# Weights, adjacency and vectors in the first stage's layouts, halves of the weights on GpSimd

### What is the reference?

```python
# x [64, 128, 128], adj [128, 128]; B, T, D = 64, 128, 128
h = relu(einsum('ts,bsh->bth', adj, x @ Wg0 + bg0))      # first stage
h = relu(einsum('ts,bsh->bth', adj, h @ Wg1 + bg1))
for p in range(1, 5):                                    # windows of p steps
    wins = h[:, :nw * p, :].reshape(B * nw, p, H)        # nw = T // p
    last = lstm_last(Wih[p-1], Whh[p-1], bih[p-1], bhh[p-1], wins)  # gates i, f, g, o
    h[:, idx, :] = last                                  # idx = arange(nw) * p + p - 1
x = layernorm(x + h)
A_norm = adj + eye(T)
deg = sum(A_norm, 0) + sum(A_norm, 1) - diagonal(A_norm)
A_hat = A_norm * rsqrt(deg)[:, None] * rsqrt(deg)[None, :]
agg = einsum('nm,bmd->bnd', A_hat, x).reshape(-1, D)
y = relu(batchnorm(agg @ W1.T + b1, g1, be1))
y = batchnorm(y @ W2.T + b2, g2, be2)
x = layernorm(x + y.reshape(x.shape))
```

### What does the change do?

The inputs are laid out before the launch: adj together with its transpose, the weights with the contracted dimension first, nine of the small vectors stacked as the columns of one array. They are loaded straight into the tiles that the stages use. bg1 is loaded into all 128 partitions by one transfer. GpSimd makes both halves of all seven groups of LSTM weights from the loaded tiles, and deg to the power -0.5 in place of ScalarE's square root and VectorE's reciprocal. The preparation of A_hat is taken in iterations 2 and 3. The order of the first loads, and which queue issues them, is changed too.

```diff
@@ -239,54 +237,44 @@
         AGG1, H1, Z2, H2, CELL = 0, 1, 2, 3, 5
         gate_bank = dict(zip(P1_GATES, bank))
         h2_bank, z2_bank, h1_bank, agg1_bank, spare = bank[NG:NG + 5]
-        P_ADJ, P_BG1, P_ROWS, P_W, P_HAT, P_LSTM = 1, 2, 3, 4, 5, 6
-        WEIGHTS_AT = {2: 0, 4: 1, 5: 2, 6: 3, 7: 4, 8: 5, 9: 6}
-
-        def by_gate(ap):
-            return ap.rearrange("p (g d) -> p g d", g=GATES)
-
         def load_lstm_weights(engine, n):
             p, k = GROUPS[n]
-            engine.dma_start(w_nat[n][:, :, :], (Wih, Whh)[k][p].rearrange("(g h) d -> h g d", g=GATES)).then_inc(w_in[n], 16)
-
-        VECTORS = ((ROW_BIH, bih.rearrange("p (g h) -> (p g) h", g=GATES), SKIPS * GATES),
-                   (ROW_BHH, bhh.rearrange("p (g h) -> (p g) h", g=GATES), SKIPS * GATES),
-                   *((row, v.rearrange("(n h) -> n h", n=size), size) for row, v, size in (
-                       (ROW_B1, b1, HALVES), (ROW_G1, g1, HALVES), (ROW_BE1, be1, HALVES), (ROW_BG0, bg0, 1),
-                       (ROW_B2, b2, 1), (ROW_G2, g2, 1), (ROW_BE2, be2, 1))))
-        VECTORS_BY_ACT = 4
-
-        def load_vector(engine, n, counter):
-            row, v, size = VECTORS[n]
-            engine.dma_start(rows[row:row + size, :], v).then_inc(counter, 16)
+            engine.dma_start(w_nat[n][:, :, :], (Wih, Whh)[k][p].rearrange("d (g h) -> d g h", g=GATES)).then_inc(w_in[n], 16)
 
         def sp_gnn1(sp):
             def load_x(c):
                 sp.dma_start(xs[c % SLOTS][:, :, :], x_v[:, c * NB:(c + 1) * NB, :]).then_inc(x_in[c % SLOTS], 16)
 
-            sp.dma_start(adj_sb[:, :], adj).then_inc(adj_in, 16)
+            sp.dma_start(adjT[:, :], adj[1]).then_inc(adjT_in, 16)
             load_x(0)
-            sp.dma_start(bg1_row[:, :], bg1.rearrange("(o d) -> o d", o=1)).then_inc(wg_in, 16)
-            sp.dma_start(wg0[:, :], Wg0).then_inc(wg_in, 16)
-            sp.dma_start(wg1[:, :], Wg1).then_inc(wg_in, 16)
+            sp.dma_start(wg0[:, :], Wg0).then_inc(wg0_in, 16)
             load_x(1)
+            sp.dma_start(wg1[:, :], Wg1).then_inc(wg1_in, 16)
             load_lstm_weights(sp, 0)
             for c in range(SLOTS, CHUNKS):
                 sp.wait_ge(agg1_made, c - SLOTS + 1)
                 load_x(c)
 
         def pool_gnn1(pool):
+            nc.gpsimd.memset(ones[:, :], 1.0).then_inc(ones_made, 1)
             nc.gpsimd.memset(ident[:, :], 0.0).then_inc(ident_zero, 1)
-            nc.gpsimd.memset(ones[:, :], 1.0).then_inc(ones_made, 1)
+            nc.gpsimd.memset(minus_half[:, :], -0.5).then_inc(half_made, 1)
             pool.wait_ge(ident_zero, 1)
             nc.gpsimd.affine_select(out=ident[:, :], in_=ident[:, :], compare_op=ALU.not_equal, fill=1.0, base=0,
                                     pattern=[[-1, 128]], channel_multiplier=1).then_inc(ident_made, 1)
-            for n in range(VECTORS_BY_ACT, len(VECTORS)):
-                load_vector(pool, n, rows_by_pool)
-            pool.dma_start(w1_nat[:, :, :], W1.rearrange("(n h) d -> h n d", n=HALVES)).then_inc(small_in, 16)
-            pool.dma_start(w2_nat[:, :, :], W2.rearrange("o (n h) -> o n h", n=HALVES)).then_inc(small_in, 16)
             for n in range(1, len(GROUPS)):
                 load_lstm_weights(pool, n)
+            pool.dma_start(w1T[:, :, :], W1.rearrange("d (n h) -> d n h", n=HALVES)).then_inc(small_in, 16)
+            pool.dma_start(w2T[:, :, :], W2.rearrange("(n h) o -> h n o", n=HALVES)).then_inc(small_in, 16)
+            pool.wait_ge(half_made, 1)
+            pool.wait_ge(dve_prep, 6)
+            nc.gpsimd.tensor_tensor(degs[:, 5:6], degs[:, 4:5], minus_half[:, 0:1], ALU.pow).then_inc(degs_root_out, 1)
+            for n, (p, k) in enumerate(GROUPS):
+                pool.wait_ge(w_in[n], 16)
+                nc.gpsimd.tensor_copy(w_hi[p][k][:, :, :], w_nat[n][:, :, :]).then_inc(prep_hi, 1)
+                pool.wait_ge(prep_hi, n + 1)
+                nc.gpsimd.tensor_tensor(w_lo[p][k][:, :, :], w_nat[n][:, :, :], w_hi[p][k][:, :, :].bitcast(F32),
+                                        ALU.subtract).then_inc(prep_lo, 1)
 
...
         def pe_gnn1(pe, before_last_cell):
-            def weight_group(n):
-
-                pe.wait_ge(w_in[n], 16)
-                need(pe, prep_lo, n)
-                for g in range(GATES):
-                    last = nc.tensor.transpose(spare[:, g * D:(g + 1) * D], w_nat[n][:, g, :], ident[:, :])
-                last.then_inc(prep_made, 1)
-
             def early(j):
 
                 if j == 0:
-                    pe.wait_ge(wg_in, 48)
-                    pe.wait_ge(ones_made, 1)
-                    pe.wait_ge(act_prep, 2)
-                    nc.tensor.matmul(bank[0][:, 128:256], ones[0:1, :], bg1_row[:, :], start=True, stop=True).then_inc(prep_made, 1)
-                    pe.wait_ge(rows_by_act, 16 * VECTORS_BY_ACT)
-                    pe.wait_ge(rows_by_pool, 16 * (len(VECTORS) - VECTORS_BY_ACT))
-                    nc.tensor.transpose(bank[1][:, 0:NROWS], rows[:, :], ident[0:NROWS, 0:NROWS])
-                    nc.tensor.matmul(bank[1][:, 128:256], ones[:, :], adjT[:, :], start=True, stop=True).then_inc(prep_made, 1)
+                    nc.tensor.matmul(bank[1][:, 0:T], ones[:, :], adjT[:, :], start=True, stop=True).then_inc(row_sums_made, 1)
+                    pe_busy_small(2)
+                    pe.wait_ge(wg0_in, 16)
                 if j == 1:
-                    pe_busy_small(2)
-                    pe.wait_ge(small_in, 32)
-                    for n in range(HALVES):
-                        nc.tensor.transpose(bank[2][:, n * D:(n + 1) * D], w1_nat[:, n, :], ident[:, :])
-                    for n in range(HALVES):
-                        last = nc.tensor.transpose(bank[2][:, (2 + n) * D:(3 + n) * D], w2_nat[:, n, :], ident[:, :])
-                    last.then_inc(prep_made, 1)
+                    pe.wait_ge(wg1_in, 16)
+                if j == 3:
+                    pe.wait_ge(ident_made, 1)
                     pe.wait_ge(dve_prep, 7)
-                    nc.tensor.transpose(bank[3][:, 0:T], a_half[:, :], ident[:, :]).then_inc(prep_made, 1)
-                if j == 2:
-
-                    pe.wait_ge(dve_prep, 9)
-                    pe.wait_ge(act_prep, 4)
+                    nc.tensor.transpose(bank[2][:, 0:T], a_half[:, :], ident[:, :]).then_inc(half_turned, 1)
+                if j == 4:
+                    pe.wait_ge(dve_prep, 8)
 
             pe.wait_ge(ones_made, 1)
             pe_busy_small(4)
-            pe.wait_ge(adj_in, 16)
-            pe.wait_ge(ident_made, 1)
-            nc.tensor.transpose(bank[0][:, 0:T], adj_sb[:, :], ident[:, :])
-            pe.wait_ge(dve_prep, 1)
-            nc.tensor.transpose(bank[0][:, 256:384], a_norm[:, :], ident[:, :]).then_inc(prep_made, 1)
-            pe_busy_small(2)
-            pe.wait_ge(act_prep, 1)
+            pe.wait_ge(adjT_in, 16)
 
...
                 c = at_chunk(j, CELL)
@@ -349,6 +312,8 @@
                     k = c % SLOTS
                     need(pe, p1_gates_out, c * NG)
                     pe.wait_ge(h2_lo_out, c + 1)
+                    if c == 0:
+                        pe.wait_ge(prep_lo, 1)
                     for g in P1_GATES:
                         ps = gate_bank[g][:, :]
...
                 early(j)
-                if j in WEIGHTS_AT:
-                    weight_group(WEIGHTS_AT[j])
...
         def act_gnn1(act):
-            for n in range(VECTORS_BY_ACT):
-                load_vector(act, n, rows_by_act)
-
-            def weight_group(n):
-                p, k = GROUPS[n]
-                act.wait_ge(prep_made, P_LSTM + n)
-                nc.scalar.copy(w_hi[p][k][:, :, :], by_gate(spare[:, :])).then_inc(prep_hi, 1)
-
-            def early(j):
-                if j == 0:
-                    act.wait_ge(prep_made, P_BG1)
-                    nc.scalar.copy(bg1_all[:, 0, :], bank[0][:, 128:256]).then_inc(act_prep, 1)
-                    act.wait_ge(dve_prep, 5)
-                    nc.scalar.activation(degs[:, 6:7], degs[:, 4:5], ACT.Sqrt).then_inc(degs_root_out, 1)
-                if j == 1:
-                    act.wait_ge(prep_made, P_W)
-                    nc.scalar.copy(w1T[:, :, :], bank[2][:, 0:2 * D].rearrange("p (n d) -> p n d", n=HALVES))
-                    nc.scalar.copy(w2T[:, :, :], bank[2][:, 2 * D:4 * D].rearrange("p (n d) -> p n d", n=HALVES)).then_inc(act_prep, 1)
-
-            act.wait_ge(prep_made, P_ADJ)
-            nc.scalar.copy(adjT[:, :], bank[0][:, 0:T]).then_inc(act_prep, 1)
-            nc.scalar.copy(a_normT[:, :], bank[0][:, 256:384]).then_inc(act_prep, 1)
+            act.dma_start(cols[:, :], vectors).then_inc(cols_in, 16)
+            act.dma_start(adj_sb[:, :], adj[0]).then_inc(adj_in, 16)
+            act.dma_start(bg1_all[:, 0, :], bg1.rearrange("(o d) -> o d", o=1).to_broadcast([128, D])).then_inc(bg1_in, 16)
...
                     nc.scalar.copy(agg1[:, :], agg1_bank[:, :]).then_inc(agg1_out, 1)
```

(83 more changed lines are left out.)

### Where does the old version spend its time?

One profiled execution on the slowest core, in us unless ns is written; L12 is line 12 of the kernel. 1 busy time (PEld: TensorE's weight loads), 2 busy tenths in 40 slices (PEclk: granted clock), 3 DMA queues, 4 the chain that ended last, 5 costly groups with the idle time before them and its releaser, 6 DMA issues.

```text
span 446.6 us, 6108 instructions
## 1 busy us (share of the span) xinstructions
PE 427.6 (96%) x2048; PEld 329.7 (74%) x2048; DVE 351.1 (79%) x789; ACT 308.7 (69%) x569; POOL 84.9 (19%) x159
## 2 busy tenths in 40 slices
PE   8899999997999999999999999999979999998994
PEld 7788888876878889999997888778746654444672
DVE  3369998898897779697877666999969995885885
ACT  3476667767768667675858555557789995881676
POOL 8000000000000000000000000228657730003783
PEclk9999999999999999999999999999999999999998
DMA  6411011200000000000000000011013200000355
GB/s 209 141 47 48 29 45 48 70 1 0 0 2 1 0 1 0 1 1 1 0 0 2 0 1 1 0 47 44 7 48 94 75 22 0 0 1 0 96 142 141
DMA packets 27144, 15.28 MB, mean 34 GB/s; under 512 B 1155, under 2 KB 26666, under 8 KB 27114
## 3 DMA queue, kind: packets, MB, share of 16 engines
q1 hardware_dynamic: 26306, 13.05, 10.1%
q0 software_dynamic: 736, 1.84, 1.2%
q10 hardware_dynamic: 72, 0.02, 0.0%
HBM read 10.70 MB, written 4.19 MB: 33 GB/s over the span
## 4 chain that ended last, share of the span: by engine, by line
PE 72%; ACT 13%; DVE 12%; issue 2%; POOL 0%; ACTq 0%; DVEq 0%; POOLq 0%
PE bank L578 8%; PE bank L580 8%; PE bank L579 8%; PE bank L901 6%; PE bank L590 5%; PE bank L592 5%; PE bank L591 5%; ACT hid L954 4%; PE bank L914 4%; ACT x L778 3%; PE bank L373 3%; PE bank L379 3%; PE bank L368 3%; PE bank L912 3%; PE bank L362 3%
## 5 line engine op out<-in xcount | busy, mean ns | idle before, releaser
L631 ACT ACTIVATE gate<-bank,gate_bias 128x512 f32<-128x512 f32 (+1 forms) x182 | 114.5, 668 | 50.5 <-PE bank L592 50.4
L822 POOL TENSOR_TENSOR h_sum<-H_hi,H_lo 128x512 f32<-128x512 f32 x16 | 21.5, 1348 | 280.3 <-DVE H_lo L693 273.0
L578 PE MATMUL bank<-H_hi,w_hi 128*128 128x512 f32 (+1 forms) x182 | 70.9, 390 | 2.9 <-ACT p_gate L420 1.3
L580 PE MATMUL bank<-H_hi,w_lo 128*128 128x512 f32 (+1 forms) x182 | 70.5, 387 | 0.0
L579 PE MATMUL bank<-H_lo,w_hi 128*128 128x512 f32 (+1 forms) x182 | 70.5, 387 | 0.0
L661 DVE TENSOR_TENSOR cell_in<-gate,gate 128x512 f32<-128x512 f32 (+1 forms) x32 | 21.5, 671 | 35.9 <-ACT gate L631 35.9
L590 PE MATMUL bank<-state_hi,w_hi 128*128 128x512 f32 (+1 forms) x128 | 49.0, 383 | 0.3 <-DVE state_lo L693 0.3
L592 PE MATMUL bank<-state_hi,w_lo 128*128 128x512 f32 (+1 forms) x128 | 48.8, 381 | 0.0
L591 PE MATMUL bank<-state_lo,w_hi 128*128 128x512 f32 (+1 forms) x128 | 48.7, 381 | 0.0
L637 ACT ACTIVATE cell_tanh<-cell 128x512 f32<-128x512 f32 (+1 forms) x50 | 30.5, 610 | 19.9 <-DVE cell L671 18.1
L578 PEld LDWEIGHTS bank<-H_hi,w_hi 128*128 128x128 f32 x182 | 34.2, 188 | 10.7 <-ACT p_gate L420 1.7
(11 more groups left out here) (142 smaller groups left out, 875.9 us busy)
## 6 DMA issues: line engine op xcount, KB each, us to landing
xs<-in_x_dram SPq DMA_DIRECT2D x16, 256.0 KB, 2.7
xr<-in_x_dram SPq DMA_DIRECT2D x16, 256.0 KB, 2.7
out_dram<-normed SPq DMA_DIRECT2D x16, 256.0 KB, 2.3
w_nat<-in_L_gnn_Wih_dram POOLq DMA_DIRECT2D x3, 256.0 KB, 5.1
w_nat<-in_L_gnn_Whh_dram POOLq DMA_DIRECT2D x3, 256.0 KB, 5.2
w_nat<-in_L_gnn_Wih_dram SPq DMA_DIRECT2D x1, 256.0 KB, 3.4
w_nat<-in_L_gnn_W_dram POOLq DMA_DIRECT2D x2, 128.0 KB, 3.1
wg<-in_L_gnn_Wg_dram SPq DMA_DIRECT2D x2, 64.0 KB
```

The source lines that it names most:

```text
L578: nc.tensor.matmul(ps, w_hi[p - 1][0][:, g, :], in_hi, start=True, stop=False)
L580: last = nc.tensor.matmul(ps, w_lo[p - 1][0][:, g, :], in_hi, start=False, stop=step == 0)
L631: nc.scalar.activation(gate[x][g][:, 0:n], gate_bank_of(x, g)[:, 0:n], FUNCS[g], bias=gate_bias[:, j:j + 1]).then_inc(gates_out[x], 1)
```

### How fast was the old version?

| | before |
|---|---|
| time, median of 3 runs | 447.95 us (447.81 to 449.2) |
| the profiled execution's own time | 448.55 us |
| its span in the profile | 446.6 us |
| TensorE matmul busy | 427.6 us (96%) |
| VectorE busy | 351.1 us (79%) |
| ScalarE busy | 308.7 us (69%) |
| GpSimd busy | 84.9 us (19%) |
| granted TensorE clock, mean | 0.997 |
| DMA packets | 27144, of which 1155 under 512 B |

### What was expected?

The first stage was taken as TensorE-bound once the pipeline is full. Gains of 2.2 us (five groups), 0.6 us (iteration 4), 1.6 us (start) and 0.3 us (W1, W2) made 4.7 us off 447.95: 443.2 us, range 441.0 to 445.5.

### What happened to the run time?

New time over old: 0.9943, so faster.

The kernel after takes 446.07 us, the median of 13 runs (444.6 to 447.75), against 448.71 us for the kernel before (13 runs, 447.81 to 449.37): a ratio of 0.9943, with a 95% interval of 0.9933 to 0.9952. It is faster by 2.6 us. The forecast was 4.7 us off 447.95 us and a range that ended at 445.5 us, so the direction was right and the size was not. (The kernel before took 0.76 us more here than in the three runs that the forecast started from.)

What follows compares the result with a forecast made beforehand.

Steps and rivals of the forecast that it cites:

- The forecast's own 1.9 us for H1: Start of the first stage: H1 of chunk 0 starts at about 7.0 and takes 1.9 us before the first bias addition.
- the 0.6 us of the group at iteration 4: Pipeline fill: removing iteration 4's weight group, with its copy and subtraction, should give another 0.6 us, an estimate.
- the 0.3 us of W1 and W2: Start of the first stage: dropping the transposes of W1 and W2 gives some 0.3 us more.
- its unlikely case: First 12 us: TensorE slow longer, GpSimd slowing VectorE, x behind weights' loads; ends at 450 us; chance of slower 0.02.

### Why was the prediction right in direction and wrong in size?

**The main cause.** The first stage is a pipeline over 16 chunks of the batch; AGG1 is TensorE's aggregation of a chunk of x, H1 the product that follows it, and the LSTM of the first chunk starts at iteration 5. The change removed 2.3 us from the steady part of this stage. The gain that it made at the start of the stage was lost to its own loads: GpSimd now issues 1.6 MB of LSTM weights back to back from 1.8 us on instead of from 5.7 us on, and x of chunk 2, issued at 6.64 us, took 7.8 us to land instead of at most 4.8 us. TensorE idled 1.55 us before it, and H1 of chunk 2 started at 17.22 us, the same as before the change. With the weights loaded one at a time after the first loads of x (W1 and W2 behind them), and nothing else changed, x took at most 4.3 us, H1 of chunk 2 started at 16.38 us, iteration 5 was 1.24 us ahead of before, and the kernel took 444.83 us (ratio to before 0.9924, against 0.9943 with the early loads). Whether it is the early issue or the burst that costs most is not separated: with only the weights' part of the change on the kernel before, where the loads are issued from 5.7 us on as before, but in the new layout, x of chunk 2 still took 7.2 us.

The Trainium skill, page "DMA: Bandwidth & Descriptors", section "Issuing engines are not separate DMA queues", says that transfers issued by different engines end up on the same 16 DMA engines and interleave. The traces agree: the engines' share was 1.07 at 414 GB/s between 8 and 10 us after the change, while x, issued by SyncE, took 7.8 us beside weights issued by GpSimd.

Point by point:

- *A group of weights (four transposes on TensorE between two iterations) costs an iteration 0.43 us, five of them 2.2 us.* Right. The distance between iterations fell from 6.08 to 5.63 us, and five gave 2.27 us. Taking the price from the distance of two iterations, and not from the 0.60 us that the transposes are busy, was the step that made this exact.
- *The later stages only start earlier.* Right. Iteration 11 is 2.66 us ahead and the last pass of products begins at 407.78 instead of 410.74, 3.0 us ahead.
- *The start gives 1.6 us, since H1 of chunk 0 begins at 7.0 and VectorE's first bias addition, which waits for H1, at 8.6.* Wrong. The forecast's own 1.9 us for H1 put the addition at 8.9, not 8.6, which makes the term 1.3 us. H1 began at 7.68, because x of chunk 0 came later (its first product at 4.57 instead of 4.32) and the filler products stand before H1. The addition began at 9.40 though H1 ended at 8.86, because VectorE had eight operations on the degrees between the row sums and it, which the forecast left out. So the addition was 0.83 us ahead instead of 1.6.
- *This gain, the 0.6 us of the group at iteration 4 and the 0.3 us of W1 and W2 are passed on to all that follows.* This is the step that failed. H1 of chunk 1 was still 1.0 us ahead; then TensorE waited for x of chunk 2, and H1 of chunk 2 was not ahead at all (0.28 us behind in a second trace of the same kernel). So of the 1.9 us of the start and of W1 and W2 nothing was left. The group at iteration 4 gave 0.39 us, not 0.6, in both traces, and there was nothing else: iteration 5 was 0.39 us ahead in one and 0.11 us in the other, where 2.5 us had been forecast. The forecast named x behind the weights' loads only in its unlikely case, though the rows of before had the DMA engines nearly full up to 14 us (a share of 0.94 to 0.98 from 10 to 14 us): all that was loaded sooner there had to push something else back. With the weights paced, iteration 5 is 1.24 us ahead; with the degrees also made before the row sums it is 2.25 us ahead, and the kernel takes 444.11 us, a ratio of 0.9907, or 4.2 us under before. That is nearly the gain forecast, from a kernel that was not the one forecast.
- The order of VectorE's start, which the forecast didn't see, matters only once x is in time, by the medians: with the weights' loads left early, making the degrees first gave a ratio of 0.9949 where the unchanged kernel on the same chip gave 0.9948; with the weights paced it gave 0.9907 after 0.9924, and all its 4 runs were faster than all 5 without it.
- *GpSimd's 14 operations, 19 us, cost nothing.* They took 13 us (seven copies of 0.61 us and seven subtractions of 1.27 us, all done by 25 us): the forecast priced all by a two-input operation of 1.35 us. They do slow VectorE while both run: one scaling of 128 columns took 1.39 us instead of 0.29 us, but in the kernel after it stood in slack. With the groups alone on the kernel before, the same contention fell on the path: 1.03 us instead of 0.17 us for 16 columns, and the first bias addition 0.94 us later. The Trainium skill, page "SBUF — State Buffer", section "Who interferes with whom", says that a VectorE instruction with two SBUF inputs contends with a GpSimd instruction that reads SBUF; the second case is of that form and the trace agrees.

What stays open is the rest of the spread. Two of the 21 runs of the kernel after took 447.75 and 447.72 us, the others at most 446.22 us. No trace was taken of either, but both had a mean granted clock of 0.992, the others 0.995 to 0.998, so time at the lower clock goes with them; where in the kernel it fell is not shown. With the groups alone, the execution of 448.22 us (the median was 446.06) had TensorE's granted clock at 0.50 from 14 to 16 us after it had idled from 10.64 to 12.58.

### What carries over to other kernels?

Before counting an earlier start as a gain, ask what else the DMA engines carry then. Where they are full, a load that is moved forward and not needed soon pushes back one that is; issue the input of the next iterations first, and pace what is wanted only much later. A part of the work that stands between the iterations of a full pipeline is priced by the distance between two iterations with and without it.

### What did the runs show of the hardware?

- GpSimd's work is not free for VectorE: with the paced weights, beside it VectorE's rounding copy of 512 columns took 1.58 us once instead of 0.7 us, and its product of 512 columns from two tiles in SBUF took 1.35 us once instead of 0.69 us. Additions with one operand in PSUM kept their 0.69 us beside GpSimd.
- In the first 10 us the granted clock reads 1.00 while two products of 512 columns took 1.92 us before, 1.18 us after, and 1.02 to 1.80 us in the experiments. At a granted 0.50 (groups alone, from 13.90 us) the same pair took 1.92 us, and later at 1.00 it took 1.02 us everywhere. So the column didn't show the slow start. The moment at which it ended differed: one trace had the 1.02 us already at 7.47 us, while in the kernel before eight products that started at 9.60 us still took 1.55 us instead of 1.05 us. The starts of two single traces compare only to about 0.7 us, the difference between 1.73 and 1.02 us in two of the experiments.
